# A transformer block on eight cores: first halves of groups 2 and 3 in front of their second halves

## What was changed

Self attention no longer goes by whole groups: the phases are (group, half) and stand in the order of `PHASES`, with the first halves of groups 2 and 3 ahead of both second halves. The output of a phase is evacuated in the next one. The first half's layernorm, transpose and queries move into the second half of group 2, its cross maxima (`xmax`, `xneg`) into the second half of group 3. The sync engine's issue order follows. The load of the second FFN weight is issued behind the packs of the second half's queries. The first half's cross packs, probabilities and outputs take other places in the arena (the slot of group 1). The variances are taken in the order in which the plan reaches them. The tables of times are set anew, and 162 fillers fewer stand in `WARM`.

```diff
+PHASES = [(0, 0), (0, 1), (1, 0), (1, 1), (2, 0), (3, 0), (2, 1), (3, 1)]
+PHASE_STEPS = [(n, tt, half) for n, half in PHASES for tt, c in STEPS if c == half]
+PHASE_UNITS = [(n, tt, c, j) for n, tt, c in PHASE_STEPS for j in range(GRP)]
+NORM_AT, TURN_AT, QUERY_AT, QUERY_PARTS_AT, MASKS_AT, XMAX_AT, XNEG_AT = 6, 19, 21, 23, 2, 9, 25
...
+    windows = [(LAST_MAX_AT, PHASE_FIRST[(1, 0)] + LAST_MAX_AT, [(1, 0), (1, 1)], [(1, 0)]),
+               (PHASE_FIRST[(1, 0)] + LAST_MAX_AT, PHASE_FIRST[(2, 1)] + LAST_OF_ALL, [(2, 0), (3, 0), (2, 1), (3, 1)],
+                [(2, 0), (3, 0), (2, 1)])]
...
-    for n in range(GROUPS):
-        for u in range(len(STEPS) * GRP):
...
+    for k, (n, tt, c, j) in enumerate(PHASE_UNITS):
+        phase = PHASES.index((n, c))
+        u = k - PHASE_FIRST[(n, c)]
...
+        if u == EVAC_AT and phase > 0:
+            yield "evach", *PHASES[phase - 1]
+        if u == OUT_AT and phase > 0:
+            yield "outh", *PHASES[phase - 1]
...
+        if (n, c) == (2, 1):
+            for piece in range(NORM_PIECES):
+                if u == NORM_AT + 3 * piece // 2:
+                    yield "norm", 0, piece
+            if u == TURN_AT:
+                yield "turn", 0
...
+        if (n, c) == (3, 1):
...
+            if XMAX_AT <= u < XMAX_AT + 16 and (u - XMAX_AT) % 2 == 0:
+                m = (u - XMAX_AT) // 2
+                yield "xmax", 0, m % 4, m // 4
+            if u == XNEG_AT:
+                yield "xneg", 0
...
 WARM = {("max", 0, 0, 0): 14,
-        ("outh", 3, 1): 3, ("xmax", 0, 0, 0): 38, ("xmax", 0, 0, 1): 15, ("xq", 1, 0): 3, ("xscore", 1, 0): 5, ("xscore", 1, 2): 1,
-        ("xscore", 2, 0): 1, ("xscore", 2, 2): 1, ("xscore", 3, 0): 1, ("xscore", 3, 1): 1, ("xmax", 1, 0, 0): 28, ("xmax", 1, 0, 1): 7,
-        ("ffn_in", 4): 13, ("t_lin", 0): 31, ("yq", 0, 0): 3, ("t_lin", 4): 28, ("max2", 0, 0, 0): 60, ("max2", 1, 0, 0): 12, ("yq", 1, 0): 3,
+        ("outh", 3, 1): 3, ("xq", 1, 0): 3, ("xscore", 1, 0): 5, ("xscore", 1, 2): 1,
+        ("xscore", 2, 0): 1, ("xscore", 2, 2): 1, ("xscore", 3, 0): 1, ("xscore", 3, 1): 1, ("xmax", 1, 0, 0): 10, ("xmax", 1, 0, 1): 7,
+        ("ffn_in", 4): 13, ("t_lin", 0): 10, ("yq", 0, 0): 3, ("t_lin", 4): 12, ("max2", 0, 0, 0): 20, ("max2", 1, 0, 0): 12, ("yq", 1, 0): 3,
         ("score2", 0, 0): 17, ("pv2", 3): 2, ("out2", 3): 2, ("score2", 4, 0): 19, ("turn_n1", 0, 1): 7, ("product", 1, 0): 10,
         ("turn_n1", 1, 0): 8, ("turn_qk", 2): 18, ("logits", 1): 3, ("product", 5, 0): 10,
         ("t_in", 0): 34, ("t_in", 1): 2, ("t_in", 2): 2, ("t_in", 3): 2, ("t_in", 4): 3, ("neg", 0, 0): 4, ("max", 0, 0, 7): 2,
-        ("max", 3, 3, 6): 5,
-        ("xscore", 0, 0): 6, ("xneg", 1): 2, ("xpv", 2): 2, ("xpv", 3): 2, ("rank", 2): 2,
+        ("xscore", 0, 0): 3, ("xneg", 1): 2, ("xpv", 2): 2, ("xpv", 3): 2, ("rank", 2): 2,
         ("s1", 0): 6, ("p1", 1): 9, ("at", 1): 3, ("t_n2", TILES): 15, ("m1", 0): 5}
 
-WARM |= {("xmax", c, i, hh): 1 for c in range(CHUNKS) for hh in range(2) for i in range(1, 4)}
+WARM |= {("xmax", 1, i, hh): 1 for hh in range(2) for i in range(1, 4)}
...
+            write_rows(sp, 2, 1)
+            arrived(sp, ("score", 1) + LAST_SCORE)
             send_queries(0)
+            write_rows(sp, 3, 1)
             load_queries(0)
             load_rows(sp, 0)
-            sp.wait_ge(piece_stats, TILES)
-            wload("wf2", WF2, "wf2", "(f p) d -> p f d", p=P)
+            sp.wait_ge(pv_done, len(PHASE_STEPS))
             load(sp, "lora", DAUX, a["daux"])
...
             send_queries(1)
             load_queries(1)
+            sp.wait_ge(piece_stats, TILES)
+            wload("wf2", WF2, "wf2", "(f p) d -> p f d", p=P)
             load_rows(sp, 1)
```

More of the change, by code:

```diff
@@ L92, with in_order @@
 TP = T + 1
[L95 to L115, removed]
+def in_order(table):
+    found = []
+    for op, n, *at in attention_plan():
+        for name in table.get((op, *at[:1]), ()) or table.get((op,), ()):
+            if found[-1:] != [(name, n)]:
+                found.append((name, n))
+    assert len(found) == len(set(found))
+    return found
+VARIANCES = {("norm", 4): ("g1",), ("g2", 1): ("g2",), ("g3", 0): ("g3",), ("g3", 4): ("lin",), ("xat", 0): ("xat",), ("stat_x", 1): ("ffn",),
+             ("stat", 1): ("n1",)}
+LEANS = {("g3", 5): ("lin",), ("xat", 1): ("xat",), ("lean",): ("ffn",)}
+SPREADS_USED = {("norm", 6): ("g1",), ("norm", 7): ("g1",), ("g2", 4): ("g2",), ("g2", 5): ("g2",), ("g3", 2): ("g3",), ("scale",): ("n1",)}
 NORM_PIECES = 8
@@ L129, in maxima_places @@
     places = {}
-    units = len(STEPS) * GRP
-    steps_work = [STEP_WEIGHT + 512 * (c + 1) - max(P * tt, 512 * c) for tt, c in STEPS for _ in range(GRP)]
+    unit_work = [STEP_WEIGHT + 512 * (c + 1) - max(P * tt, 512 * c) for _, tt, c, _ in PHASE_UNITS]
+    rest = half_order(0, 1)[EARLY_MAXIMA:]
     for u in range(LAST_MAX_AT):
[L133 to L137, removed]
+        places[u] = rest[len(rest) * u // LAST_MAX_AT:len(rest) * (u + 1) // LAST_MAX_AT]
+    windows = [(LAST_MAX_AT, PHASE_FIRST[(1, 0)] + LAST_MAX_AT, [(1, 0), (1, 1)], [(1, 0)]),
+               (PHASE_FIRST[(1, 0)] + LAST_MAX_AT, PHASE_FIRST[(2, 1)] + LAST_OF_ALL, [(2, 0), (3, 0), (2, 1), (3, 1)],
+                [(2, 0), (3, 0), (2, 1)])]
+    for first, last, halves, turned in windows:
+        maxima = [at for m, half in halves for at in half_order(m, half)]
+        ends = {2 * TPB * (k + 1) + 3: phase for k, phase in enumerate(halves) if phase in turned}
         work = [ROW_WEIGHT + P * (st + 1) for _, _, _, st in maxima]
         done, passed = 0, 0
-        total = sum(steps_work[u] for _, u in window)
-        for n, u in window:
-            passed += steps_work[u]
+        total = sum(unit_work[first:last])
+        for u in range(first, last):
+            passed += unit_work[u]
             while done < len(maxima) and sum(work[:done + 1]) * total <= passed * sum(work):
-                places.setdefault((n, u), []).append(maxima[done])
+                places.setdefault(u, []).append(maxima[done])
                 done += 1
-                if done == len(maxima) // 2 + 3:
-                    places[(n, u)].append(("neg", m, 0))
+                if done in ends:
+                    places[u].append(("neg",) + ends[done])
         assert done == len(maxima)
     return places
+LAST_OF_ALL = 22
 def attention_plan():
@@ new lines, in attention_plan @@
+    for k, (n, tt, c, j) in enumerate(PHASE_UNITS):
+        phase = PHASES.index((n, c))
+        u = k - PHASE_FIRST[(n, c)]
+        if k in (NEG_AT, PHASE_FIRST[(1, 0)] + NEG_AT):
+            yield "neg", n, 1
+        if k == PHASE_FIRST[(2, 1)] + LAST_OF_ALL + 2:
+            yield "neg", 3, 1
+        yield "score", n, tt, c, j
+        if (n, c) == (0, 0) and u in (1, 3):
+            yield "project", 0, EARLY_STEPS + 2 + u // 2
+        if u == EVAC_AT and phase > 0:
+            yield "evach", *PHASES[phase - 1]
+        if u == OUT_AT and phase > 0:
+            yield "outh", *PHASES[phase - 1]
+        if (n, c) == (0, 0) and CONTEXT_AT <= u < CONTEXT_AT + 10:
+            yield from context_plan(u - CONTEXT_AT)
+        if (n, c) == (1, 0) and CONTEXT2_AT <= u < CONTEXT2_AT + 10:
+            yield from second_context_plan(u - CONTEXT2_AT)
+        if (n, c) == (2, 1):
[4 more added lines that the diff above has]
+                yield "turn", 0
+            if u in (QUERY_AT, QUERY_AT + 2):
+                yield "xq", 0, (u - QUERY_AT) // 2
+            if u in (QUERY_PARTS_AT, QUERY_PARTS_AT + 2):
+                yield "xqm", 0, (u - QUERY_PARTS_AT) // 2
+        if (n, c) == (3, 1):
+            if u == MASKS_AT:
+                yield "masks", 0
+            if XMAX_AT <= u < XMAX_AT + 16 and (u - XMAX_AT) % 2 == 0:
[3 more added lines that the diff above has]
+                yield "xneg", 0
+        yield from places.get(k, [])
+        if k % GRP == PV_LAG and k > GRP:
+            yield ("pv",) + PHASE_STEPS[k // GRP - 1]
@@ L199, in attention_plan @@
+    yield ("pv",) + PHASE_STEPS[-1]
     yield "evach", GROUPS - 1, 1
@@ L395 @@
          ("stat_x", 0): -1.9, ("stat_x", 1): -0.4, ("t_lin", 0): -1.1, ("t_lin", 1): -0.7, ("t_xat", 0): 0.3,
-         ("take_rows", 0): -0.4, ("take_turned", 1): 0.4, ("turn", 0): 40.5, ("turn", 1): 0.6, ("turn_n1", 0): -0.8,
+         ("take_rows", 0): -0.4, ("take_turned", 1): 0.4, ("turn", 0): 40.5, ("turn", 1): -4.0, ("turn_n1", 0): -0.8,
          ("turn_n1", 1): 1.1, ("turn_qk", 0): 25.2, ("turn_qk", 1): 30.8, ("w1", 0): 54.1, ("w1", 1): -40.2,
-         ("weights", 0): 11.7, ("weights", 1): 15.2, ("wf1", 0): -9.9, ("wf1", 1): 27.5, ("wf2", 0): -4.2, ("wf2", 1): -6.9,
@@ L399 @@
[L399 to L407, removed]
+         ("weights", 0): 11.7, ("weights", 1): 15.2, ("wf1", 0): -9.9, ("wf1", 1): 27.5, ("wf2", 0): 11.1, ("wf2", 1): -6.9,
@@ new lines @@
+         ("xat", 0): -2.2, ("xat", 1): -1.1, ("xat_norm", 0): -0.7, ("xat_norm", 1): -0.3, ("xevac", 0): -4.5,
```

(87 more changed lines are left out.)

75 lines of the change are left out of this document (21 added, 54 removed).

## The program it belongs to

```python
# block 1: attention layer of 16 heads of 16, causal, then cross attention, then FFN
x0 = _layernorm(x)
h = _ln(mha(x0, x0, x0, Wq1, Wk1, Wv1, causal=True) + x0, g1, be1)      # self attention, 1024 x 1024
h = _ln(h + mha(h, ctx, ctx, Wq2, Wk2, Wv2, causal=False), g2, be2)     # cross attention, ctx has 77 rows
h = _ln(h + relu(h @ Wf1 + bf1) @ Wf2 + bf2, g3, be3)
x = x + h
# block 2: linear layer with a low-rank addition
x = x + _layernorm(x) @ (W + up_aux @ (lora_up @ (lora_down @ down_aux))).T + b
# block 3: second cross attention on ctx, masked
x = x + masked_mha(_layernorm(x), ctx, ctx, Wq, Wk, Wv)
# block 4: gated q, k, v of 8 experts, causal attention with one head of 128, then 8 gated experts
x = x + moe_block(x)
```

## The kernel as it stood

| what | before |
|---|---|
| median of 3 runs | 592.59 us (591.82 to 607.6) |
| profiled execution's own time | 588.78 us |
| its span on the slowest core | 586.7 us |
| spans of the eight cores | 579.9 to 586.7 us |
| TensorE busy | 528.7 us (90%), 3192 matmuls |
| of it, filler matmuls on zeros | 122.4 us, 498 matmuls |
| VectorE busy | 360.8 us (61%) |
| ScalarE busy | 234.3 us (40%) |
| GpSimd busy | 182.5 us (31%) |
| chain that ended last | TensorE 53%, VectorE 23%, DMA 8%, issue 5% |

### Profiler output for the unedited kernel

One profiled execution on the slowest core, in us unless ns is written; L12 is line 12 of the kernel. 1 busy time (PEld: TensorE's weight loads), 2 busy tenths in 40 slices (PEclk: granted clock), 3 DMA queues, 4 the chain that ended last, 5 costly groups with the idle time before them and its releaser, 6 DMA issues.

```text
span 586.7 us, 8968 instructions; the slowest of 8 cores (579.9 to 586.7 us)
## 1 busy us (share of the span) xinstructions
PE 528.7 (90%) x3192; PEld 305.8 (52%) x3192; DVE 360.8 (61%) x802; ACT 234.3 (40%) x514; POOL 182.5 (31%) x273
## 2 busy tenths in 40 slices
PE   7899879889897998989989999969899998998998
PEld 3345533433332334433569594544436666685788
DVE  4287758677775556327475758363556797874365
ACT  3430247567665740613862615024355022003172
POOL 4920241322223315040481702190023008207110
PEclk9889989999999798999999999999999999999999
DMA  7457731050110044370000001945304300002000
GB/s 204 91 141 202 199 108 35 1 161 30 28 15 2 1 104 59 104 144 22 1 1 2 1 1 30 277 70 116 51 5 161 127 0 1 1 1 73 0 1 19
DMA packets 31514, 37.98 MB, mean 65 GB/s; under 512 B 10458, under 2 KB 27888, under 8 KB 30832
## 3 DMA queue, kind: packets, MB, share of 16 engines
q1 hardware_dynamic: 30992, 34.25, 24.2%
q0 software_dynamic: 288, 3.15, 1.8%
q10 hardware_dynamic: 192, 0.02, 0.0%
HBM read 30.33 MB, written 6.79 MB: 63 GB/s over the span
## 4 chain that ended last, share of the span: by engine, by line
PE 53%; DVE 23%; DMA 8%; issue 5%; SPq 4%; ACT 4%; POOL 2%; DVEq 0%; ACTq 0%; POOLq 0%
PE PS L896 49%; DMA BC<-in_bcast 3%; DVE negm L2196 3%; DMA qk_parts<-ARENA 2%; DVE ARENA L2431 2%; DVE H L1946 2%; DVE H L1963 1%; DVE stats L1936 1%; DVE H L1954 1%; DVE ARENA L2263 1%; SPq L1495 1%; ACT ARENA L1715 1%; DMA ARENA<-xq_parts 1%; PE PS L1086 1%; DMA xq_parts<-ARENA 1%
## 5 line engine op out<-in xcount | busy, mean ns | idle before, releaser
L896 PE MATMUL PS<-ARENA 128*17 128x512 f32 (+13 forms) x840 | 137.7, 435 | 18.4 <-DVE negm L2196 8.3
L896 PE MATMUL PS<-zeros 128*128 128x512 bf16 x498 | 122.4, 389 | 10.4 <-DVE ARENA L2263 3.3
L1715 ACT ACTIVATE ARENA<-PS 128x512 f32<-128x512 f32 (+3 forms) x192 | 85.0, 494 | 63.2 <-PE PS L896 56.9
L2196 DVE TENSOR_REDUCE negm<-PS 128x1 f32<-128x128 f32 (+7 forms) x128 | 90.5, 751 | 26.9 <-PE PS L896 25.9
L896 PEld LDWEIGHTS PS<-ARENA 128*17 128x17 f32 (+4 forms) x840 | 40.8, 98 | 87.8 <-issue 41.4
L896 PEld LDWEIGHTS PS<-zeros 128*128 128x128 bf16 x498 | 48.1, 100 | 71.1 <-issue 14.4
L2547 POOL TENSOR_SCALAR_AFFINE_SELECT ARENA<-ARENA 128x128 f32<-128x128 f32 x128 | 37.3, 300 | 133.0 <-ACT ARENA L1715 131.4
L2520 POOL TENSOR_TENSOR rstd<-var,halves 128x4 f32<-128x4 f32 (+1 forms) x17 | 18.0, 1060 | 155.1 <-DVE var L1941 85.0
L896 PE MATMUL PS<-WQKVP,TRR 128*128 128x512 f32 x144 | 45.7, 398 | 1.1 <-DVE ARENA L2431 1.1
L1627 ACT ACTIVATE H<-X,lean,rstd 128x256 f32<-128x256 f32 x32 | 16.7, 592 | 57.4 <-DVE lean L1931 57.4
L896 PE MATMUL PS<-ARENA,W 77*17 77x512 f32 (+2 forms) x152 | 33.9, 457 | 1.6 <-ACT ARENA L1790 1.0
(11 more groups left out here) (281 smaller groups left out, 859.1 us busy)
## 6 DMA issues: line engine op xcount, KB each, us to landing
ARENA<-in_w SPq DMA_DIRECT2D x2, 2048.0 KB, 12.1
ARENA<-qk_parts SPq DMA_DIRECT2D x16, 192.0 KB
ARENA<-in_wqkv POOLq DMA_DIRECT2D x2, 1536.0 KB, 13.2
ARENA<-qk_parts SPq DMA_DIRECT2D x16, 128.0 KB
ARENA<-in_wf SPq DMA_DIRECT2D x2, 1024.0 KB, 10.8
BC<-in_bcast SPq DMA_DIRECT2D x1, 1792.0 KB, 19.1
qk_parts<-ARENA SPq DMA_DIRECT2D x2, 768.0 KB, 10.4
xq_parts<-ARENA SPq DMA_DIRECT2D x4, 384.0 KB, 4.2
```

What stands on the lines that cost most here:

```text
L896: return nc.tensor.matmul(o, lhsT, rhs, start=start, stop=stop, **kw)
L1715: ins = nc.scalar.activation(PROB[GRP * (step % 2) + j][:, 0:w], PS[:, uses[key][0], 0:w], ACT.Exp, scale=HD ** -0.5)
L2196: ins = v.tensor_reduce(negm[:, n % 2, at_column:at_column + 1], PS[:, bank:bank + 2, :].rearrange("p b s -> p (b s)")[:, 0:P * (st + 1)], ...
```

## On the chip

The kernel now needs 8.1% more time.

| what | before | after |
|---|---|---|
| median | 593.4 us (4 runs) | 640.85 us (4 runs, 636.46 to 644.65) |
| ratio to before | 1 | 1.081, 95% interval 1.0643 to 1.0977 |
| profiled execution, its span | 588.78 us, 586.7 us | 644.65 us, 642.8 us |
| mean granted clock of the cores | 0.975 to 0.990 | 0.881 to 0.919 |
| TensorE busy | 528.7 us (90%) | 532.3 us (83%) |

The change made the kernel 8% slower. The seven experiments ran in two sets; on the chip of the second set the kernel before itself took 592.22 to 647.39 us, so its three kernels are read by their ratios, which leave disturbed runs out.

What follows compares the result with a forecast made beforehand. It took TensorE to be held up where self attention ends, by waits for the first half's cross queries and row maxima, covered by fillers. Transition 20 us plus later 5 minus stall 5 gave 20 us: 572 us, range 558 to 586.

Steps and rivals of the forecast that it cites:

- The transition: End of self attention: 85 fillers fewer at 0.237 us, 20 us kept out for good.
- 77 fillers fewer: After the transition: 77 of the 162 removed fillers, 18 us, most of which comes back as waits.
- 5 us of gain: After the transition: what stays of 18 us once waits for VectorE and for loads come back.
- The maxima cost the same there: First half's eight cross maxima, moved under self attention, were claimed to cost no more there.
- 5 us of stall: Self attention, group 2's second half: the first half's normalization meets group 3's last maxima on VectorE, 5 us lost.
- The second half's own chain: Its normalization and turn get shorter, no longer sharing VectorE with eight maxima of 796 ns; no separate size given.
- the two ways that the forecast named: At the transition: the first half's heads fill the wait for the second half's queries; that half's own chain gets shorter.
- Fillers as a price: One filler counted as 0.237 us, so the 162 removed from the list are 38 us.
- The named way to the other side, 592 us: Second half's chain sets everything after it, loses only some 6 us of maxima, and self attention's stalls take them back.

## Afterwards

### Why the prediction was wrong

Forecast were 572 us, between 558 and 586; measured were 640.85. The main cause is the new order of the late stages, which the change brought in its tables of times: with these tables as before and everything else changed, the kernel took 605.34 us in place of 640.85 (ratios to before 1.017 and 1.081), so 35.5 of the 47 us lost are the order's. On the mean of the eight cores of the profiled executions it is 34.9 us, of which 27.8 lie between the end of self attention and the end of the FFN's first layer (131.2 us with the new order, 103.4 with the old) and 7.3 behind it.

- **The transition: a gain, but smaller and by another way.** The argument was that the first half's queries and maxima lie under self attention, so that its heads start where self attention ends and fill the wait for the second half's queries; 20 us were counted. In the changed kernel they do start there, 2.9 us behind the last exponential on core 0 where it was 32.7, and the stretch to the end of the FFN's first layer got longer, not shorter (116.4 to 131.2 us on the mean of the cores). With the tables as before this stretch took 103.4 us, a gain of 13.0 us; but there the heads start 21.9 us behind self attention, and TensorE idles 11.1 us for the second half's normalization. So in the kernel that gains, the heads do not fill that wait. What shows there is a shorter chain of the second half (below).
- **The step that failed: the late stages were taken to keep their order and their cover.** The forecast counted 77 fillers fewer there and 5 us of gain, took the early heads for pure gain, and never asked what the new tables do to the two halves. They list the first half's heads 8 us and its FFN 16 us earlier, against second-half heads 14 us later. Before, one half's normalization on VectorE ran under the other half's matmuls, and both halves' units of the FFN's first layer came in one piece of 42.5 us. In the changed kernel the first half's FFN is used up early, the pieces lie 91.1 us apart, and TensorE idles 8.95 and 9.31 us for normalizations that have no cover. With the tables as before the piece is 42.9 us long again. Of the 34.9 us on the mean of the cores, 22.0 are idle time of TensorE (111.0 against 89.0 us) and 12.9 longer busy time of the same matmuls, at a mean granted clock of 0.91 against 0.94. With only the second half's entries as before the kernel took 662.69 us (ratio 1.113 against 1.081 for the change), so the second half being late isn't needed for the loss, and the first half being ahead, with the weight splits and the experts as changed, is enough. The mirrored case wasn't tried, so how the other entries share the 35.5 us stays open. Behind the FFN's first layer nothing was gained either way: with the tables as before that part took 262.8 us, where the kernel before took 258.4.
- **Part of that: the weight split.** TensorE idles 7.93 us ahead of the second FFN layer. This is not the later load: with the load early again the wait was 7.9 us as before and the time no better (ratio 1.091). GpSimd splits the weight behind the lower parts of the hidden units, in the plan's order, while the first half's second layer was moved ahead. With the tables as before the last piece starts at 283.3 us, 32 us ahead of the layer, and the wait is gone; the split alone wasn't moved in any run.
- **Self attention: missed by far.** "The maxima cost the same there" and 5 us of stall was the count; it ended 22.8 us later on core 0 and 22.5 on the mean of the cores, with 12.9 us more of TensorE idle, 11.7 more of matmuls that aren't fillers and 2.0 less of fillers. Group 3's maxima now come sooner, while its pack (the queries and keys of the group, loaded from DRAM) is still loaded behind the row writes of group 1: 6.6 us of wait. Loading the pack earlier gave 630.46 us, 10.4 less by the medians, and ended self attention 6.1 us sooner on the mean of the cores. The other 16.4 us weren't isolated. Of the 11.7 us of matmuls, the eight maxima that moved in are 3.7 us (0.46 us each); the other 8 go, as an estimate, with the clock of that stretch, which fell from 0.99 to 0.91 on core 0. What makes the remaining 6 us of idle time wasn't tested.
- **The second half's own chain: shorter only in the old order.** It was to gain from a VectorE without maxima. From the end of self attention to the last send of its queries it took 242.8 - 207.9 = 34.9 us on core 0 before and 264.2 - 230.7 = 33.5 after, because the tables list its steps later. With the tables as before it took 259.3 - 235.1 = 24.2 us: the gain was there, and the new order gave it away. Of the two ways that the forecast named, this is the one that shows in the kernel that gains; that these 10.7 us make up most of the transition's 13.0 is read from the traces and wasn't tested.
- **Fillers as a price: a wrong yardstick.** 162 fillers at 0.237 us were 38 us of assumed room. Taking 103 of them out of the kernel before changed its time by a ratio of 1.002 (0.9992 to 1.0048). They stand in waits, and what is counted there is the wait, not the filler. Put back in the changed kernel, where the waits lie elsewhere, the same 103 added 23.2 us of busy time and took 2.6 us of idle time away. A busy share of 90% for TensorE with 122.4 us of fillers in it says little of the room that is left; the Trainium skill, "Trainium Kernel Development and Optimization", section "Performance Expectations", says that matmul busy time is a bad metric for how close a kernel is to its roofline, because matmuls are pipelined. That busy time says little is borne out here, by way of the fillers and the clock (532.3 us busy at 640.85 us, 528.7 at 593.4).
- **The clock: a part of the price that follows the waits.** The granted clock fell from 0.98 to about 0.91, and it is tempting to blame the fillers. But with 103 back in the changed kernel the clock hardly rose (0.911 to 0.923 against 0.881 to 0.919) and the time went up to 661.47 us. The low stretches follow the uncovered waits: in the 8.95 us in which TensorE waited for VectorE the clock fell to 0.50 and stayed there for the first matmuls behind it. The Trainium skill, "TensorE: Matmul & The Clock Gate", section "HAM oscillation — how this bites in real kernels", describes that pattern in a matmul kernel that waits for DMA, where the matmuls behind each wait start slow, and advises, as one of two ways, to restructure that kernel's loop so that the engine stays warm. Here the order put back did more for the clock (0.932 to 0.954) than the fillers did. The price is not small: of the 49.1 us that the mean core takes longer than before, TensorE idles 56.1 more, runs fillers for 32.9 less, and spends 25.9 more on the same 2694 other matmuls.
- **The range** was too narrow for a change that sets 39 entries of the tables anew. The named way to the other side, 592 us, took the second half's chain and stalls in self attention for the whole risk, and left the order out.

The order and the pack together are most of the loss, and by the traces not all of it: with the tables as before and the pack loaded early the ratio was 1.0165 (0.9987 to 1.0342), which leaves it open, but the mean span of the eight cores was 590.1 us against 583.6. Self attention is 14.9 us longer there than before, the stretch behind it 12.9 shorter, and the rest 4.4 longer.

### What to carry to other kernels

When two halves of a pipeline cover each other's waits, moving one ahead is not a gain by itself: ask at each of its vector chains which matmuls will still be left to run under it, and look in the trace whether paired stages stay in one piece. Read a diff's schedule tables as the change itself, since 35.5 of 47 us came from them here, and try the structural part with the old tables first. Don't price idle room by its fillers, and when an operation's order moves ahead, move its loads and its preparations on the other engines with it.

### What the runs showed that was not expected

- The same 103 fillers cost about 20 us in the changed kernel (640.85 to 661.47) and nothing in the kernel before (ratio 1.002).
- The cores of one execution, all with the same code, differ by several us in when self attention ends (229.0 to 235.4 us in the changed kernel), so a difference of a few us read on one core alone shows little.
- Of the two orders of the late stages, the one that lets the first half's heads start at once is the slower: with the heads 2.9 us behind self attention the kernel took 640.85 us, with the heads 21.9 us behind it 605.34.
- A weight that landed earlier changed nothing, as GpSimd took it up at its place in the program's order: the wait for it was 7.93 us with the late load and 7.9 with the early one.
